# Grouped attention: two pairs of one key group weighed together, transposes two pairs behind the scores, a re-ordered query phase

### What does this kernel compute?

```
q = (_layernorm(x) @ Wq + bq)  -> [b, 16 heads, 56, 128];  q = _rmsnorm(q, qn_w)
k = (ctx @ Wk + bk)            -> [b, 4 groups, 1500, 128]; k = _rmsnorm(k, kn_w)
v = (ctx @ Wv + bv)            -> [b, 4 groups, 1500, 128]
k, v = each group repeated for its 4 heads
scores = einsum('bhsd,bhed->bhse', q, k) / sqrt(128) + mask
out = einsum('bhse,bhed->bhsd', softmax(scores), v)
x = x + tanh(g) * (out.reshape(b, 56, 2048) @ Wo)
```

### What does the change do?

`W` takes two pairs of a key group at once: `probsT` becomes one buffer of 256 columns, and 12 matmuls of 224 columns serve both, every second step, where 24 of 112 did. `T` moves from one step behind `S` to two. `grouped_plan` is written anew: each step is `S`, `E`, `N`, `T(m-2)`, then keys (`K` 0; `KT` 0 and `K` 1; `KT` 1 and `K` 2; `KT` 2), `KS`, `V` (third 2 of the half before, none, 0, 1), `Y`, `W` in odd steps, and the context, which starts one step later.

In the query phase `turn(u-1)` stands behind `product(u)`; the order in a slot is `norm(u+2)`, `rows(u+1)`, `product(u)`, `turn(u-1)`. There are four square buffers. Batch 0's context (three thirds), the mask, `kept` (wo, 2 MB, and bk) and the split of wk and wv move into this block: ahead of everything else on ACT and POOL (the weights' low parts on POOL behind `norm` 2), ahead of the stores on SP. `split_weights` goes, and with it a barrier.

```diff
-        plan = skewed(PAIRS, ("norm", "rows", "product", "turn"))
+        plan = [(op, slot - late) for slot in range(-2, PAIRS + 1) for op, late in (("norm", -2), ("rows", -1), ("product", 0), ("turn", 1))
+                if 0 <= slot - late < PAIRS]
...
             def _(sy):
                 early.begin(sy)
+
+                def third(j):
+                    sy.dma_start(raw[:, :, :], w["ctxT"][0][:, :, j * THIRD:(j + 1) * THIRD]).then_inc(s["ctx_in"], 16)
+
+                third(0)
+                sy.wait_ge(s["padded"], 1)
+                for r in (0, SLOT):
+                    sy.dma_start(mask[r:r + SQ, :], w["mask"][0]).then_inc(s["mask_in"], 16)
+                kept.begin(sy)
                 early.wait(sy)
+                for j in (1, 2):
+                    sy.wait_ge(s["low_done"], j)
+                    third(j)
...
             def _(a):
+                for j in range(3):
+                    a.wait_ge(s["ctx_in"], 16 * (j + 1))
+                    a.activation(ctx_high[:, :, j * THIRD:(j + 1) * THIRD], raw[:, :, :], ACT.Copy).then_inc(s["high_done"], 1)
+                early.wait(a)
+                for name in ("wk", "wv"):
+                    a.activation(parts[name][0][:, :, :], early.tensors[name][:, :, :], ACT.Copy).then_inc(s["w_high"], 1)
...
 def grouped_plan():
-    plan = [(op, (0, j)) for j in range(3) for op in "HB"]
+    plan = []
     for j in range(3):
-        plan += [("K", (0, 0, j)), ("KS", (0, 0, j)), ("V", (0, 0, j)), ("KT", (0, 0, j))]
+        plan += [("K", (0, 0, j)), ("KS", (0, 0, j))] + [("V", (0, 0, j))] * (j < 2) + [("KT", (0, 0, j))]
     for m in range(8 * B):
...
-        plan += [("S", m), ("E", m), ("N", m)] + before + [("T", m - 1)] * (m > 0) + sums + [("Y", m // 16 - 1)] * (m % 16 == 1 and m > 16)
-        plan += after + [("W", m - 1)] * (m > 0) + late + context
-    m = 8 * B - 1
-    return plan + [("T", m), ("W", m), ("Y", PAIRS - 1)]
+        keys = {0: make("K", 0), 1: make("KT", 0) + make("K", 1), 2: make("KT", 1) + make("K", 2), 3: make("KT", 2)}[i % 4]
+        rows = {0: [("V", (*last, 2))], 1: [], 2: make("V", 0), 3: make("V", 1)}[i % 4]
+        sums = {0: make("KS", 0), 1: make("KS", 1), 2: make("KS", 2), 3: []}[i % 4]
+        context = [(op, (b + 1, i - 3)) for op in "HB"] if 3 <= i <= 5 and b + 1 < B else []
+        plan += [("S", m), ("E", m), ("N", m)] + [("T", m - 2)] * (m > 1) + keys + sums + rows
+        plan += [("Y", m // 16 - 1)] * (m % 16 == 2 and m > 16) + [("W", (m - 3) // 2)] * (m > 2 and m % 2 == 1) + context
+    m = 8 * B
+    return plan + [("T", m - 2), ("T", m - 1), ("W", m // 2 - 1), ("Y", PAIRS - 1)]
...
-                    out = bank[:, 0:128].rearrange("p (h q) -> p h q", h=2)[:, :, 0:SQ]
-                    for n in range(NKC):
-                        moving = probsT[m % 2][:, n, :].rearrange("p (h q) -> p h q", h=2)[:, :, 0:SQ]
-                        mm = pe.matmul(out, values[:, n, (i // 2) * 128:(i // 2 + 1) * 128], moving, start=(n == 0), stop=(n == NKC - 1))
+                    out = bank[:, 0:256].rearrange("p (h q) -> p h q", h=4)[:, :, 0:SQ]
+                    for k in range(NKC):
+                        moving = probsT[:, k, :].rearrange("p (h q) -> p h q", h=4)[:, :, 0:SQ]
+                        mm = pe.matmul(out, values[:, k, group * 128:(group + 1) * 128], moving, start=(k == 0), stop=(k == NKC - 1))
```

More of the change, by code:

```diff
@@ L884, in grouped_queries @@
         rows = [st.sb(f"rows{i}", [128, HEADS, 128]) for i in range(2)]
-        squares = [st.sb(f"squares{i}", [128, 512]) for i in range(2)]
+        squares = [st.sb(f"squares{i}", [128, 512]) for i in range(4)]
         square_sum = [st.sb(f"square_sum{i}", [128, HEADS]) for i in range(2)]
@@ L1007, in _ @@
             def _(g):
+                for j in range(3):
+                    cols = slice(j * THIRD, (j + 1) * THIRD)
+                    g.wait_ge(s["high_done"], j + 1)
+                    g.tensor_tensor(ctx_low[:, :, cols], raw[:, :, :], whole(ctx_high[:, :, cols]), ALU.subtract).then_inc(s["low_done"], 1)
                 for op, u in plan:
@@ L1024, in grouped_queries @@
         st.reset()
[L1027 to L1045, removed]
@@ L1058, in make @@
         def make(op, j):
-            return [(op, (*to, j))] * there
-        before = {0: make("K", 0), 1: make("KT", 0) + make("V", 0), 2: make("KT", 1) + make("V", 1), 3: make("KT", 2) + make("V", 2)}[at]
-        after = {0: make("K", 1), 1: make("K", 2), 2: [], 3: []}[at]
-        sums = {0: make("KS", 0), 1: [], 2: [], 3: []}[at]
-        late = {0: make("KS", 1), 1: make("KS", 2), 2: [], 3: []}[at]
-        context = [(op, (b + 1, i - 2)) for op in "HB"] if 2 <= i <= 4 and b + 1 < B else []
@@ L1078, in grouped_attention @@
         parts = {name: [weights.sb(f"{name}_{part}", [128, 2, 512], F32R) for part in ("high", "low")] for name in ("wk", "wv")}
-        grouped_queries(nc, core, early, queries_dram)
-        split_weights(nc, early, parts)
+        raw = weights.sb("raw", [128, 2, THIRD])
+        ctx_high, ctx_low = (weights.sb(n, [128, 2, SK], F32R) for n in ("ctx_high", "ctx_low"))
+        mask = weights.sb("mask", [128, SK])
+        grouped_queries(nc, core, w, early, kept, queries_dram, parts, raw, ctx_high, ctx_low, mask)
         early.end()
@@ L1098, in grouped_attention @@
         queries_high, queries_low = (st.sb(n, [128, HEADS, SLOT], F32R) for n in ("queries_high", "queries_low"))
-        mask = st.sb("mask", [128, SK])
         soft = [st.sb(f"soft{i}", [128, SK]) for i in range(3)]
-        probsT = [st.sb(f"probsT{i}", [KC, NKC, 128]) for i in range(2)]
+        probsT = st.sb("probsT", [KC, NKC, 256])
         tops = [st.sb(f"tops{i}", [128, 3]) for i in range(2)]
@@ L1263, in _ @@
             def _(v):
-                v.memset(mask[:, :], 0.0).then_inc(s["padded"], 1)
                 v.memset(outT[:, :, :], 0.0).then_inc(s["made"], 1)
-                kept.wait(v)
                 for op, at in plan:
```

104 lines of the change are left out of this document (50 added, 54 removed).

### Where does the old version spend its time?

How to read it: one execution, slowest core, us unless ns; L and a number is a source line. 1 busy time by engine, 2 the same in 40 slices (tenths; PEclk the granted TensorE clock), 3 DMA queues, 4 the chain that set the end, 5 groups by cost and what they waited for, 6 DMA issues and landing times. The chain is left out here.

```text
span 5088.8 us, 83520 instructions
## 1 busy us (share of the span) xinstructions
PE 4223.1 (83%) x31498; PEld 3448.4 (68%) x31498; DVE 2639.4 (52%) x6067; ACT 2155.9 (42%) x3843; POOL 1642.8 (32%) x1226
## 2 busy tenths in 40 slices
PE   6999248886877879779999967559999999999967
PEld 5777137665666734457777754359999999999963
DVE  5777544445757611256666663435545545555432
ACT  5778235552222211145655643224444444444421
POOL 3332013332212112111111101446556556556531
PEclk9999569998888989979998989779999999999988
DMA  3332031110000032121111110420000001001002
GB/s 118 102 102 83 24 135 49 48 56 16 1 1 1 1 111 87 32 67 41 54 36 48 42 51 16 104 70 26 30 30 25 30 23 32 30 21 34 25 1 65
DMA packets 144387, 237.64 MB, mean 47 GB/s; under 512 B 75869, under 2 KB 117597, under 8 KB 134989
## 3 DMA queue, kind: packets, MB, share of 16 engines
q1 hardware_dynamic: 144028, 232.75, 14.5%
HBM read 214.75 MB, written 17.98 MB: 46 GB/s over the span
## 5 line engine op out<-in xcount | busy, mean ns | idle before, releaser
L686 DVE CUSTOM_DVE_ANT_0 xh_soft<-xh_s,xh_mask 128x500 f32<-128x500 f32 x768 | 490.9, 675 | 147.6 <-PE xh_s L598 143.1
L1237 PE MATMUL xg_o<-xg_probsT,xg_values 125*128 125x112 f32 x3072 | 371.7, 278 | 80.5 <-DVE xg_probsT L1319 70.7
L1309 DVE CUSTOM_DVE_ANT_0 xg_soft<-xg_s,xg_mask 128x500 f32<-128x500 f32 x384 | 247.0, 677 | 356.5 <-PE xg_s L1214 356.5
L850 ACT ACTIVATE xh_probsT<-xh_t 125x512 f32<-125x512 f32 x640 | 339.2, 598 | 209.4 <-PE xh_t L608 209.3
L608 PEld LDWEIGHTS xh_t<-tables,xh_soft 128*125 128x125 f32 x3072 | 378.4, 195 | 67.7 <-issue 45.3
L1237 PEld LDWEIGHTS xg_o<-xg_probsT,xg_values 125*128 125x128 f32 x3072 | 357.9, 194 | 91.3 <-issue 80.9
L608 PE MATMUL xh_t<-tables,xh_soft 128*125 128x128 f32 x3072 | 413.1, 289 | 6.1 <-ACT xh_probsT L850 4.3
L843 ACT ACTIVATE xh_soft<-xh_soft,xh_neg_max 128x1500 f32<-128x1500 f32 x256 | 392.6, 1545 | 17.8 <-DVE xh_neg_max L694 17.8
L870 POOL TENSOR_TENSOR xh_ctx_low<-xh_ctxT,xh_ctx_high 128x1000 fp32r<-128x1000 f32 x96 | 223.8, 2349 | 518.3 <-ACT xh_ctx_high L830 514.6
L1409 POOL TENSOR_TENSOR xg_soft<-xg_soft,xg_recip 128x1500 f32<-128x1500 f32 x128 | 343.9, 2687 | 10.0
L1364 ACT ACTIVATE xg_soft<-xg_soft,xg_neg_max 128x1500 f32<-128x1500 f32 x128 | 198.5, 1551 | 310.0 <-DVE xg_neg_max L1313 310.0
(11 more groups left out here) (475 smaller groups left out, 10854.3 us busy)
## 6 DMA issues: line engine op xcount, KB each, us to landing
xh_ctxT<-ctxT SPq DMA_DIRECT2D x32, 1500.0 KB, 7.4
x_ctxT<-ctxT SPq DMA_DIRECT2D x18, 1500.0 KB, 6.3
xh_values<-ctx SPq DMA_DIRECT2D x16, 1500.0 KB
xg_raw<-ctxT SPq DMA_DIRECT2D x48, 500.0 KB, 4.2
f1b_weight<-f_weights SPq DMA_DIRECT2D x32, 448.0 KB, 4.4
xh_mask<-mask_BxSxS_ff SPq DMA_DIRECT2D x32, 328.1 KB
f1b_wgu<-f_wgu SPq DMA_DIRECT2D x33, 256.0 KB, 2.8
x_queries<-xq_high SPq DMA_DIRECT2D x16, 512.0 KB, 5.0
```

Of the source, the lines that this page charges most:

```text
L686: v.tensor_tensor_reduce(soft[m % 8][:, j * THIRD:(j + 1) * THIRD], bank[:, 0:THIRD], add, 1.0, -3.0e38, ALU.add, ALU.max, tops[g % 2][:, ...
L850: a.activation(probsT[m % 4][:, 4 * q:4 * q + 4, :], bank[0:KC, :].rearrange("p (i n) -> p i n", i=4), ACT.Copy).then_inc(copied, 1)
L1237: mm = pe.matmul(out, values[:, n, (i // 2) * 128:(i // 2 + 1) * 128], moving, start=(n == 0), stop=(n == NKC - 1))
L1309: v.tensor_tensor_reduce(soft[m % 3][:, cols], bank[:, 0:THIRD], mask[:, cols], 1.0, -3.0e38, ALU.add, ALU.max, tops[m % 2][:, j:j + 1]).t ...
```

### What were the times without the change?

| | us |
|---|---|
| runs | 5102.99, 5095.03, 5081.27 (median 5095.03) |
| profiled execution | 5090.6, its span 5088.8 |
| PE, DVE, ACT, POOL busy | 4223.1, 2639.4, 2155.9, 1642.8 |
| query phase, from its first DVE instruction to the weights block | 3144.2 to 3316.7 |
| first keys on PE; first scores of pair 0 seen by DVE | 3338.3; 3386.4 |
| last output product on PE begins | 4919.5 |

### What was predicted before the run?

PE was taken to bound the pairs, while nothing was full in the query phase. Pairs 78 plus front 17 make 95 us off the profiled 5090.6, so 4995 us (chance 0.50), with a range of 4965 to 5030.

### Faster or slower?

Run time went down by 1.6%.

| | before | after |
|---|---|---|
| median of the runs | 5092.08 (4 runs) | 5011.51 (4 runs) |
| ratio, 95% interval | | 0.9842, 0.9819 to 0.9865 |
| profiled span | 5088.8 | 5013.1 |
| block's first copy on DVE to the first scores | 3144.2 to 3384.6: 240.4 | 3143.9 to 3369.8: 226.0 |
| first scores to the last output product | 3384.6 to 4919.5: 1534.9 | 3369.8 to 4839.9: 1470.1 |

The median fell by 80.6 us; the forecast was 95. The front (here up to the first scores) gave 14.4 us (forecast 17), the pairs 64.8 (78). What stands behind them, which the change does not touch, took 3.9 us longer.

What follows compares the result with a forecast made beforehand.

Steps and rivals of the forecast that it cites:

- The front: Query phase and loads up to the first keys: 17 us gained, between -6 and 30.
- the pairs: Stretch of scores, keys, values and `W` over all batches: 78 us gained.
- The new `W`: On PE, 24 records of 224 columns take 4.5 us, priced from `Y`; two old ones cost 5.2.
- `W` gains nothing from its width: Rival: `W` stays at 5.2 us, 45 us come back, 5040 in all; chance 0.12.
- the weight load is not hidden: Rival on PE: the wider stream stops hiding the weights' load, `W` takes 7.1 us, 5161 in all; chance 0.04.
- The waits: PE's waits ahead of `W` go; smaller ones come at `KT`, `V` and `K` from late keys and context.
- `KT` 2: Fourth step of a half: PE waits 1.0 us for the keys' chain, covered by `Y` in seven batches.
- `K` 0: Fifth step: PE waits 0.6 us for the context's first third on POOL.
- `K` 1: PE waits 1.6 us for the context's second third, which stands on POOL behind `KS` 0.
- `V` 0: Third step: PE waits 0.3 us for the banks of `KT` 1.
- The last four steps: End of the last batch, with no keys to make: 45.4 us before, 32.3 of work plus 1.5 wait after, 11 gained.
- The clock: Rival: PE's new waits at `KT` 2, `K` 0 and `K` 1 lower the granted clock, 5114 us; chance 0.06.

Runs made afterwards that it cites:

- the narrow kernel: The changed kernel, but each `W` of two pairs is two runs of 12 matmuls of 112 columns, not one of 224: 5068.2 us, ratio to before 0.9952.
- the changed kernel's second profile: The changed kernel run once more, unaltered, as the measure for later kernels: 5017.9 us, ratio to before 0.9848.

### Why was the prediction right?

**The new `W`.** 4.5 us from `Y`'s columns; measured 4.37. The saving was a little larger than the forecast's (0.84 each by the narrow kernel, against 0.7). "`W` gains nothing from its width" and "the weight load is not hidden" fell. (The section of the Trainium skill that the prediction cites, "The mechanism" of "TensorE: Matmul & The Clock Gate", names a background weight buffer beside the row groups; the prediction left that out. The trace, in which 24 records took 4.37 us together with their loads, agrees with a load that is hidden; what hides it no run here shows.) What was missing from the argument is the floor: I took 112 columns at 0.108 as a price by columns. The price of the new `W` did not need it, since it came from `Y`.

**The waits.** Each stood where the sum put it: `KT` 2 1.0 forecast, 0.78 measured; `K` 0 0.6, 0.51; `K` 1 1.6, 1.20; `V` 0 0.3, none that the view marks; `KT` 0 and `KT` 1 none after the start. `Y` covered `KT` 2 in the first halves that have one (8 waits in 16 first halves, 15 in 15 second ones). Halves: 43.4 and 45.6 by the sum, 43.6 and 45.8 measured. A batch gained 3.5 us (92.9 to 89.4), with `Y` 4.5 (99.8 to 95.3); forecast 3.8 and 4.8. The waits were smaller than summed and the halves still 0.2 longer, because PE's own work is 42.8 in a first half and 43.3 in a second, not 42.1.

**The last four steps: the term that was mis-sized.** 11 us were forecast, from the work that is left and the end's own wait of 1.5; 3.0 were gained (45.4 to 42.3), and 4.7 in the changed kernel's second profile (40.7). The sum took over the rule that in odd steps keys or values stand between `T` and `W`, where there are none: two waits of 2.7 and 2.6 came back, in both profiles. In the first, one `W` behind such a wait took 6.3 instead of 4.4 besides, and that is no part of the change. With 1.9 us missing in batch 0 (93.2 to 91.3; its waits at `KT` 0 and `KT` 1 of 2.0 and 2.8, behind a slow start, were not in the sum) and 3.3 in the other batches together, this is the 13 us between 78 and 64.8.

**The front.** First product 3171.5 forecast, 3171.99 measured; turns 18.0, measured 18.1 on average; first keys 3329, 3331.4; `KT` 11.0 behind the first keys, 11.6. The mean of the turns is right by luck: a full one takes 19.0, 1.0 more than forecast, and the last is 4.3 shorter, since nothing is normalised in it, which the sum left out. In the full turns the products took 8.2 to 9.7, where 8.8 were taken (the one from 3205.8 to 3215.3 ran at a granted clock of 0.72), and two of DVE's steps beside POOL took 1.4 us longer together (below).

**The clock.** The granted clock was 1.00, which is 2.4 GHz, from 3390 to 4600, and on to the last four steps: waits of 1.2 us did not lower it, as the rows of before had said (the window's row: from and to, length, busy PE, granted clock, DMA share, GB/s).

```profile
3390.00:4600.00 1210.00, 1168.68 (x8063) 1.00 0.10 29
```

**Behind the change.** Of the 3.9 us, 2.9 were lost in the last feed-forward block, in which two groups of the same 16 matmuls took 8.9 and 7.8 instead of 7.8 and 6.1, at granted clocks of 0.68 and 0.78 instead of 0.78 and 1.00. Nothing of the change runs there. In the profiles of the experiments, with the same code, the stretch from the last output product to the end took 168.5 to 172.9 us, so that a loss by the change is not shown; what sets the clock there was not tried.

### What carries over to other kernels?

Price a matmul by its record: here 56 columns cost as much as 112, and by the price of 224 a wider one begins to cost more at some 135 (0.110 / 0.182 x 224, an estimate), so join the narrow ones first. Then walk the new order engine by engine and ask of each pair of steps what stands between producer and consumer, in the ramp, in the steady state and at the end apart; the sum was off most at the end, where the neighbours were other ones. Loads moved ahead of a block cost their whole chain, 23 to 24 us here; inside it they cost 1.6 in turns of 18 us, and 6.3 in turns of 12, two turns apart.

### What did the runs show of the hardware?

- A record of 56 columns takes as long as one of 112: 0.111 and 0.110 us, each with its own 128 weights; 224 columns take 0.182. The load and the stream overlap: 224 columns cost no more than `Y`'s price by columns (0.188). At a granted clock of 0.54 to 0.56 (the last three `W` of the kernel with 56 columns) a record took 0.19 to 0.20. The Trainium skill ("TensorE: Matmul & The Clock Gate", "LDWEIGHTS (loading the stationary operand)") prices a load by its columns; by its formula 128 take 107 ns, an estimate, and the floor at a clock of 1.00 agrees with it. That the load makes the floor is argued and not shown: no run here has short records that keep their weights, and a transpose of 125 columns, with weights of its own, took 0.096 (`KT`, 0.77 / 8).
- Two of the layer norm's DVE instructions take three times as long while POOL scales rows (3202.03 to 3206.16 in the changed kernel): the copy 0.86 us where it took 0.28 in the turn ahead, the end 1.25 where it took 0.41, and so in four turns. The three between them, which make the statistics, took 0.43, 0.18 and 0.15 in either turn. Beside POOL's power of 16 columns (3184.95 to 3187.86) the end did not take longer.

```profile
3184.49 0.28 DVE L200 COPY xq_x<-x_all 128x256 f32<-128x256 f32 x1
3185.56 0.41 DVE L212 TENSOR_SCALAR xq_xn<-xq_x,xq_mv,xq_rstd 128x256 f32<-128x256 f32 x1
...
3202.36 0.86 DVE L200 COPY xq_x<-x_all 128x256 f32<-128x256 f32 x1
...
3204.01 1.25 DVE L212 TENSOR_SCALAR xq_xn<-xq_x,xq_mv,xq_rstd 128x256 f32<-128x256 f32 x1
...
3202.03 4.13 POOL L1056 TENSOR_TENSOR xq_rows<-xq_rows,xq_square_rstd 128x512 f32<-128x512 f32 x4
```

- The stages ahead, the same code in each kernel, took up to 24 us more or less from run to run (the block began at 3133.8 to 3158.2). What moves them was not tried.
